# A transformer tower on one core: single fp32 products for two 128-column blocks per head, and reordered steps

**Profiler page.** How to read it: one execution, slowest core, us unless ns; L and a number is a source line. 1 busy time by engine, 2 the same in 40 slices (tenths; PEclk the granted TensorE clock), 3 DMA queues, 4 the chain that set the end, 5 groups by cost and what they waited for, 6 DMA issues and landing times.

```text
span 2849.9 us, 36801 instructions
## 1 busy us (share of the span) xinstructions
PE 2709.1 (95%) x13296; PEld 2240.6 (79%) x13296; DVE 1373.7 (48%) x3311; ACT 1321.9 (46%) x3017; POOL 1037.5 (36%) x822
## 2 busy tenths in 40 slices
PE   3899999999999999999999999999999999999978
PEld 2788888888878877888887887888888877888853
DVE  4444444554544445455454544445544445544431
ACT  2444444444455555445445555543535555544412
POOL 3233333333344444433324444443333444443311
PEclk9999999999999999999999999999999999999989
DMA  4122223322222222522322223242232222322310
GB/s 128 52 75 69 72 75 112 81 71 71 82 78 78 86 78 73 141 68 67 98 65 68 85 80 88 91 113 70 67 93 71 82 76 76 89 85 68 109 62 33
DMA packets 116557, 229.87 MB, mean 81 GB/s; under 512 B 13837, under 2 KB 13837, under 8 KB 116282
## 3 DMA queue, kind: packets, MB, share of 16 engines
q1 hardware_dynamic: 108954, 202.36, 24.2%
q0 software_dynamic: 7424, 25.17, 3.5%
HBM read 210.70 MB, written 16.78 MB: 80 GB/s over the span
## 4 chain that ended last, share of the span: by engine, by line
PE 84%; DVE 7%; ACT 5%; issue 2%; DMA 1%; POOL 0%; SPq 0%; ACTq 0%; DVEq 0%; POOLq 0%
PE fb L399 21%; PE fb L401 21%; PE fb L400 21%; PE tp L419 4%; PE sc L400 3%; PE sc L401 2%; PE sc L399 2%; PE pv L399 2%; PE pv L401 2%; PE pv L400 2%; DVE prob L732 2%; ACT w_hi L575 2%; ACT prob L591 1%; PE fb L445 1%; PE fb L554 1%
## 5 line engine op out<-in xcount | busy, mean ns | idle before, releaser
L863 POOL TENSOR_TENSOR w_lo<-w_raw,w_hi 128x512 fp32r<-128x512 f32 x688 | 887.1, 1308 | 1497.4 <-ACT w_hi L575 1495.9
L399 PE MATMUL fb<-xn_hi,w_hi 128*128 128x512 f32 x1536 | 605.0, 394 | 14.0 <-DVE q_lo L753 8.8
L575 ACT ACTIVATE w_hi<-w_raw 128x512 fp32r<-128x512 f32 x688 | 409.4, 627 | 416.4 <-PE fb L401 386.3
L401 PE MATMUL fb<-xn_hi,w_lo 128*128 128x512 f32 x1536 | 600.2, 391 | 0.0
L400 PE MATMUL fb<-xn_lo,w_hi 128*128 128x512 f32 x1536 | 600.0, 391 | 0.0
L399 PE MATMUL fb<-at_hi,w_hi 128*128 128x512 f32 x1024 | 406.6, 397 | 8.1 <-DVE hacc L765 3.4
L591 ACT ACTIVATE prob<-sc,neg_max 128x128 f32<-128x128 f32 (+3 forms) x512 | 263.0, 526 | 305.8 <-DVE neg_max L724 305.8
L401 PE MATMUL fb<-at_hi,w_lo 128*128 128x512 f32 x1024 | 400.6, 391 | 0.0
L400 PE MATMUL fb<-at_lo,w_hi 128*128 128x512 f32 x1024 | 399.8, 390 | 0.0
L399 PEld LDWEIGHTS fb<-xn_hi,w_hi 128*128 128x128 f32 x1536 | 289.0, 188 | 82.4 <-DVE q_lo L753 13.9
L401 PEld LDWEIGHTS fb<-xn_hi,w_lo 128*128 128x128 f32 x1536 | 288.8, 188 | 61.4
(11 more groups left out here) (129 smaller groups left out, 3955.4 us busy)
## 6 DMA issues: line engine op xcount, KB each, us to landing
w_raw<-in_w_qkv SPq DMA_DIRECT2D x384, 256.0 KB, 2.7
w_raw<-in_w_dense SPq DMA_DIRECT2D x256, 256.0 KB, 2.6
h_tok<-in_pos SPq DMA_DIRECT2D x16, 512.0 KB, 6.1
h_rows<-hacc SPq DMA_DIRECT2D x32, 256.0 KB, 2.1
w_raw<-in_w_up SPq DMA_DIRECT2D x24, 256.0 KB, 2.7
w_raw<-in_w_down SPq DMA_DIRECT2D x24, 256.0 KB, 2.6
end_up<-in_w_up SPq DMA_DIRECT2D x8, 256.0 KB, 5.4
end_down<-in_w_down SPq DMA_DIRECT2D x8, 256.0 KB, 5.6
```

The lines of the kernel that those rows point to most:

```text
L399: pe.matmul(dst, a_hi, b_hi, start=first, stop=False)
L401: return pe.matmul(dst, a_lo, b_hi, start=False, stop=last)
L575: act.activation(w_hi[:, m % RW, :], w_raw[:, m % RAW, :], copy).then_inc(w_rounded, 1)
L863: pool.tensor_tensor(w_lo[:, m % RW, :], w_raw[:, m % RAW, :], w_hi[:, m % RW, :], ALU.subtract)\
```

**Timings so far.**

| what | value |
|---|---|
| timed runs, median | 2847.16 us |
| profiled execution, its own time | 2851.69 us |
| its span in the profile | 2849.9 us |
| TensorE busy (PE) | 2709.1 us, 95% |
| VectorE busy (DVE) | 1373.7 us, 48% |
| ScalarE busy (ACT) | 1321.9 us, 46% |
| mean granted TensorE clock | 0.989 |
| PE busy, 400 to 700 us (steady units) | 296.70 of 300 us |
| PE waits for `prob` (DVE L732) | 21.1 us in 15 waits |
| PE waits named at 80 to 200 us (first unit) | 4.5 + 2.0 + 1.5 + 0.7 us |
| PE waits named at 2680 to 2775 us (last unit and what follows) | 2.8 + 2.8 + 2.5 + 1.7 + 1.5 + 1.4 + 0.9 + 0.4 us |

**Computes.**

```python
h = tok(x)                       # sum over 8 clipped table shards, + 8*bias + pos; h: (4, 512, 1024) f32
h = h + attn(layernorm(h))       # causal, 32 query heads on 8 key/value heads, head size 128
h = h + ffn(layernorm(h))        # 16 blocks of 64 -> 256 -> 64 with exact GELU, on permuted features

def attn(q):
    qs, ks, vs = split(q @ w_qkv.T, [4096, 5120])
    scores = einsum('bskgd,btkd->bkgst', qs.., ks..) / sqrt(128)
    scores = where(tril, scores, lowest)
    probs = softmax(scores, axis=-1)
    return einsum('bkgst,btkd->bskgd', probs, vs..).reshape(...) @ w_dense.T
```

**Modification.** Score tile 0 and value block 3 of every head become one fp32 product of 128 columns each. For that `q_first`, `k_first`, `pt_last` and `v_last` hold unsplit copies, and the splits of those parts go. The exponentials get a step E of their own (right behind S where the order has none). The orders around batch changes and MLP units are altered. The last unit's heads go to tiles of their own, so that its dense tiles may stand among its PV steps, and its own first two dense tiles are begun with three heads (d) before the fourth is ready.

```diff
-FIRST = ("S0 N0 Q2 H0 H1 Ta0 H2 Tb0 S1 Q3 H3 N1 H4 H5 Ta1 H6 Tb1 S2 H7 Q0 N2 PV0 Ta2 Tb2 S3 PV1 K N3 Q1 Ta3 "
-         "PV2 Tb3 V PV3 VT")
+FIRST = ("S0 N0 Q2 H0 Ta0 H1 Tb0 H2 S1 H3 E1 N1 Q3 H4 Ta1 PV0 Tb1 H5 S2 H6 E2 N2 H7 Q0 Ta2 PV1 Tb2 S3 K N3 Q1 Ta3 PV2 "
+         "Tb3 V PV3 VT")
...
-MLP0 = ("S0 N0 Q2 Y0 H0 Ta0 Y1 H1 Tb0 f S1 H2 N1 Q3 H3 D0 Ta1 H4 D1 Tb1 H5 S2 p F H6 D2 N2 H7 D3 r D4 D5 D6 D7 u0 PV0 "
-        "u1 Ta2 u2 Q0 u3 Tb2 S3 P PV1 o N3 K R Ta3 U0 PV2 U1 Tb3 U2 Q1 U3 V PV3 VT")
...
+MLP0 = ("S0 N0 Q2 Y0 Ta0 H0 Y1 Tb0 f H1 S1 H2 E1 N1 Q3 H3 Ta1 D0 Tb1 H4 S2 H5 E2 p F D1 H6 D2 N2 H7 D3 r D4 D5 D6 D7 "
+        "u0 PV0 u1 Ta2 u2 Q0 u3 Tb2 S3 P N3 PV1 o R K Ta3 U0 PV2 U1 Tb3 U2 Q1 U3 V PV3 VT")
...
-LAST = ("S0 N0 Q2 D0 Ta0 D1 Tb0 S1 N1 Q3 W D2 D3 Ta1 D4 Tb1 S2 D5 D6 N2 D7 PV0 Ta2 Tb2 S3 PV1 PV2 N3 Ta3 Tb3 PV3")
+LAST = ("S0 N0 Q2 D0 Ta0 D1 Tb0 S1 N1 Q3 W D2 Ta1 PV0 Tb1 S2 D3 D4 N2 D5 Ta2 PV1 Tb2 S3 D6 N3 D7 PV2 Ta3 d0 Tb3 d1 "
+        "PV3")
...
-                for t in range(TT):
+                pe.matmul(sc[:, 0, 0:P], q_first[:, q, :], k_first[:, :], start=True, stop=True)
+                for t in range(1, TT):
                     at, c = SC_AT[t]
-                    w = max(256, P * (t + 1))
+                    w = P * (t + 1)
...
+                for j in range(TT - 1):
+                    at = slice(PT_OFF[j], PT_OFF[j] + S - j * P)
+                    product(pv[:, j * P:S], v_hi[:, j, :], v_lo[:, j, :], pt_hi[:, r, at], pt_lo[:, r, at],
+                            j == 0, False)
+                pe.matmul(pv[:, S - P:S], v_last[:, :], pt_last[:, r, :], start=False, stop=True).then_inc(pv_full, 1)
...
+                elif s.kind == "d":
+                    dense(Step("D", *s[1:]), 0, HQ - 1)
                 elif s.kind == "D":
...
+                    begun = Step("d", *s[1:]) in tally.at
+                    dense(s, HQ - 1 if begun else 0, HQ).then_inc(job_full, 1)
...
-                if s.kind == "S":
+                if s.kind == "E":
                     act.wait_ge(max_ready, head(s) + 1)
...
-                    dst = k_hi[:, :] if s.kind == "K" else q_hi[:, s.i % 2, :]
-                    act.activation(dst, fb[:, bank(s), :], copy).then_inc(split_hi, 1)
+                    if s.kind == "K":
+                        act.activation(k_first[:, :], fb[:, bank(s), 0:P], copy)
+                        act.activation(k_hi[:, :], fb[:, bank(s), :], copy).then_inc(split_hi, 1)
+                    else:
+                        act.activation(q_first[:, s.i % 2, :], fb[:, bank(s), 0:P], copy)
+                        act.activation(q_hi[:, s.i % 2, P:S], fb[:, bank(s), P:S], copy).then_inc(split_hi, 1)
...
-                    dve.tensor_tensor(pt_lo[:, r, S:896], tp[:, 1, 0:384], pt_hi[:, r, S:896], ALU.subtract)
-                    dve.tensor_tensor(pt3_lo[:, r, P:2 * P], tp[:, 1, 384:S], pt3_hi[:, r, P:2 * P],
-                                      ALU.subtract).then_inc(tpb_free, 1)
+                    dve.tensor_tensor(pt_lo[:, r, S:896], tp[:, 1, 0:384], pt_hi[:, r, S:896], ALU.subtract)\
+                       .then_inc(tpb_free, 1)
```

**Forecast.** The prediction took TensorE to bound the kernel, busy for 2709 of 2850 us. Its terms, 36 - 3 + 8 + 5 - 2 = 44 us saved, gave a forecast of 2803 us, between 2790 and 2820.

**Outcome.** Change in run time: -2.4%.

The changed kernel takes 2776.99 us, the median of 3 runs (2776.71 to 2778.45), against 2847.16 before: 70 us less, a ratio of 0.9755 with a 95% interval of 0.9740 to 0.9771. The profiled execution itself took 2776.71 us, with a span of 2774.9.

What follows compares the result with a forecast made beforehand.

Steps and rivals of the forecast that it cites:

- the products: Score tile 0 and value block 3 of every head: one fp32 product replaces three split ones, 0.14 us at 256 places, 36 us.
- the last unit: Last unit: dense tiles moved into TensorE's gaps win 8 us of some 8 us idle and as much lost to the clock.
- new waits: Shorter cover for VectorE and ScalarE, and extra 128-column copies on ScalarE, take back about 2 us.
- TensorE bounds the kernel: Steady units: TensorE, busy 2709 of 2850 us, issues products back to back, so a product removed comes straight off the time.
- switching back to split products: First split product after fp32 work is slow: about 0.09 us for one value step in four, taking back 3 us.
- The way to a slower kernel that the prediction named: At 256 places: switching costs 0.2 us more and ScalarE's extra copies hold the banks, about 2870 us; chance of slower 0.02.
- the reordering of the first and the MLP units: First and MLP units: TensorE waits 8.7 us and about 9 us per batch; new orders win some 5 us.

**Why the prediction was right in direction and wrong in size.**

**The main cause.** The change takes off 70 us by two independent parts: the single fp32 products give 30.4 us (measured alone: 2814.42 us against 2844.81) and the new orders with the last unit's separate tiles give 42.3 (alone: 2802.68 against 2844.95). The prediction gave 33 to the products and 13 to the orders, 8 of them for the last unit and 5 for all the other reorderings, less 2 for new waits.

**Right: TensorE bounds the kernel, and a product taken off it comes straight off the time.** A steady unit (one without the MLP) went from 75.30 to 74.47 us with the products alone, and it didn't move with the orders alone (75.29).

**Right in mechanism and nearly in size: the products.** 0.14 us saved at each of the 256 places was to give 36 us, less 3 for switching back to split products. In the trace a value block takes 0.22 us where three split products took 0.36, and the scores save the same. In the MLP at the end an fp32 product of 512 columns, two records of 0.44 us, costs 3.9 times a split one of 0.23 us. The Trainium skill, in FP8 and Floating Point Precision, section TensorE Precision Notes, gives true FP32 four passes through the array, and the trace agrees with it. Eight places at 0.14 would make 1.12 us in a steady unit, and it gained 0.83. The second head's values, ahead of a split product, paid 0.11 us for the switch, as the prediction had allowed for. What it missed inside this term is the third head's values: they stand between the two parts of the fourth head's transposes. The second part waits for the first to be copied out, so the shorter values only lengthen that wait: from the start of the values to those transposes it was 2.31 us before and 2.37 after. The way to a slower kernel that the prediction named, 0.2 us more for switching at each of the 256 places, did not appear. It would have been 51 us and a time of about 2854; the rest of the 2870 us given for it had no figure.

**Right in mechanism: the last unit.** The prediction counted 8 us of some 16, idle time and clock together. With this unit's order and the shared tiles put back, the kernel took 2786.91 us, 9.9 more than with the change; 8.3 us of it lie behind the start of that unit in the trace, 7.3 of them idle time. The clock makes this term uncertain: in this unit it was at half for 17.1 us in one stretch before the change and for 6.8 with the order put back, and with the new orders but the split products the unit and all behind it took 13.4 us less than before.

**Wrong: some 5 us for the reordering of the first and the MLP units.** This is the step that failed. With the first unit's order alone put back the kernel took 2788.06 us, 11 us more; with the two MLP orders alone put back it took 2795.94, 19 us more. So this term was 30 us and not 5, and some 3 more came from the reordered batch changes (1.0 us each in the trace with the orders alone). In the traces the first unit and the twelve MLP units took 28.7 us longer with the old orders (10.4 and 18.3). Of this 21.9 us are TensorE's idle time (6.0 and 15.9); the other 6.8 fit the clock, which was at half there for 17.1 us, worth at most 8.5. The prediction listed 8.7 us of waits in the first unit and about 9 for each batch with MLP units, some 36 us in all, and then took a seventh of them with no row to support that; 22 us of idle time went. It also counted the clock only in the last unit, though the stretch from 80 to 200 us had a granted clock of 0.96 in the profile before. The 2 us that it set aside for new waits were too few as well: the profile after has 24 waits for the MLP's GELU, 15.5 us in all, that the one before doesn't have. They are already taken off in the measured gains.

**What the reordering did there.** In an MLP unit, the softmax scaling of the fourth head stood on VectorE behind the eviction of the second head's values, and a remainder of the MLP input stood behind the key projection's. TensorE waited 1.1 us for the one and 0.9 for the other, one shortly after the other. The waits of such a unit before (batch 1, unit 2) and after (us in total, times, longest):

```profile
PE tp L419 <- DVE prob L732: 1.1, 1, 1.1
PE fb L399 <- DVE y_lo L830: 0.9, 1, 0.9
PE fb L399 <- DVE q_lo L753: 0.7, 1, 0.7
...
PE fb L413 <- ACT g_raw L683: 1.3, 2, 0.7
PE fb L413 <- DVE q_lo L773: 0.7, 1, 0.7
```

So 2.0 us of waits went and 1.3 came. With the scaling alone moved back a common MLP unit lost 0.4 us; with both moved back it lost 0.9 at full clock. The first MLP unit of a batch, where more steps moved, lost 2.4. In the first unit of all, two waits for the scaled probabilities, 1.8 and 2.7 us, went away. There, too, these scalings (of the second and third heads) took 3.1 us before and take 1.3 now.

**The clock.** Before, it fell to 1.2 GHz behind such waits: twice in the first unit, for 10.2 us in all, and in 6 of the 12 MLP units for 3.4 us each, at 1.5 us lost per unit. After the change it stays at 2.4 GHz from the first unit to the end of the last unit's attention. The profile of the kernel before spent 64.7 us at half clock, the one after 14.3; work that fills such a time is done in half of it at the upper level (products of 512 columns 0.23 us apart against 0.43), so this is worth at most 25 of the 75 us between the two profiled spans. In the 70 us between the medians it is worth less: executions of the kernel before took from 2843.24 us at a mean granted clock of 0.993 to 2852.48 at 0.989, and the profiled one, 2851.69 at 0.989, is among the long ones. The Trainium skill, in TensorE: Matmul & The Clock Gate, section What's actually happening, calls the lower level the default from which activity releases the engine, and the section on HAM oscillation warns of falling back in every round of a loop. The traces agree in part: the clock fell again behind idle stretches in later units, but not in every unit with the same waits. It fell in 6, 2 and 1 of 12 units in three profiles of the old MLP orders.

**What stays open.** No run kept the scaling in its old place and moved GpSimd's work away from it, so how much of the MLP units' gain is the queue and how much the slow scaling is read from the timeline alone; the same holds for the first unit. In the first unit, the first MLP unit of each batch and the last unit several steps moved at once, and no run separates them. The batch changes were not put back alone: their 3 us are read from the traces.

**What to carry to other kernels.**

When an engine is saturated, the waits that the profile names on it are time that a reordering can win: here 22 of some 36 us of them in the first and the MLP units, and some 7 us of clock on top. Look at the granted clock of each stretch, not at the mean of the span. Price a reordering wait by wait against what will stand there instead (in an MLP unit 2.0 us went and 1.3 came), and give no lump discount. An unsplit fp32 product paid here where the split form was padded: 128 columns in 0.22 us against three products of 256 columns in 0.36.

**What the runs showed of the hardware that had not been expected.**

The four scalings of one head's probabilities take 1.27 to 1.28 us in all 65 cases of the profile before in which GpSimd is idle, and 2.26 to 3.18 us in the 60 in which it works beside them for more than half of the time; in a steady unit the third head's take 2.26 and the fourth's 3.17 us, with GpSimd's subtraction beside them for 53% and 73% of that time. In the 3 others the subtraction began behind the scaling, which took 1.27 us. No named wait of VectorE shows this; it shows in the length of its records alone. The Trainium skill, in SBUF — State Buffer, section Who interferes with whom, says that VectorE and GpSimd share one pair of ports, that operations like this scaling can ask for it, and that the second comer is held for the whole instruction of the other. The lengths here agree with that, though no run moved GpSimd's work alone; the change leaves 50 of 128 scalings above 2 us, where there were 60.

The time from the start to the first unit differs between runs of kernels that begin alike, from 85.0 to 87.1 us, as the waits behind the gathered rows do (35.8 us after, 37.4 with the last unit's order put back). A difference of 2 us between two kernels can lie there.
